# A build turn reordered: one instruction for two weighted planes, small steps placed between one-hots, transposing batches spaced out

## What was changed

`KWH` and `ph` change their layout so that the two planes of a group are next to each other, and one instruction with twice the elements makes both. `make_keys`, `rows_stats` and `rows_done` become steps placed one or two at a time behind the one-hots of successive groups, without `step`'s wait behind each: the wait comes a group later. The first turn's keys and the last turn's rows are made as before, in a row. Transposing batches 5 and 6 move from groups 9 and 10 to 10 and 11 (odd block), and from 22 and 23 to 23 and 24 (even block). ScalarE's square roots move from groups 5 and 16 to 7 and 18, its copy of the keys from 19 to 21, and TensorE's transposes of the keys from 17 to 19.

```diff
@@ -61,9 +61,10 @@
 TB = 8
 NTB = -(-NB // TB)
 PSC = 4096.0
-TRO = {0: 0, 2: 1, 4: 2, 6: 3, 8: 4, 9: 5, 10: 6}
-TRE = {13: 0, 15: 1, 17: 2, 19: 3, 21: 4, 22: 5, 23: 6}
+TRO = {0: 0, 2: 1, 4: 2, 6: 3, 8: 4, 10: 5, 11: 6}
+TRE = {13: 0, 15: 1, 17: 2, 19: 3, 21: 4, 23: 5, 24: 6}
 OHAT = {4: 0, 6: 1, 8: 2, 10: 3, 13: 4}
+ROWSAT = ((5, 6, 7, 13, 14, 15, 16), (16, 17, 18, 21, 22, 23, 24))
 OUTAT = {12: 0, 14: 1, 16: 2, 18: 3, 20: 4}
 ODDAT = {g: (6 * (g - 3) - max(0, g - 8), 6 * (g - 2) - max(0, g - 7)) for g in range(3, 12)}
@@ -188,7 +189,7 @@
         KL = sb("KL", [BN, 2, P], F32)
         KPF = sb("KPF", [P, 2 * BN + DT], F32)
         kl = sb("kl", [P, 2 * BN, 2], F16)
-        ph = sb("ph", [P, 2, DT, 2], F16)
+        ph = sb("ph", [P, DT, 2, 2], F16)
         lnst = sb("lnst", [BN, QG, 6], F32)
         lnmv = sb("lnmv", [BN, QG, 2], F32)
         lnsd = sb("lnsd", [BN, QG], F32)
@@ -224,7 +225,7 @@
             W = sb("W", [P, NB, BN], F32, lay0)
             KOH = sb("KOH", [P, OG * OG, K2], F16, lay0)
             LOH = sb("LOH", [P, OG * OG, P], F16, lay0)
-            KWH = sb("KWH", [P, 2, OG * OG, K2], F16, lay0)
+            KWH = sb("KWH", [P, OG * OG, 2, K2], F16, lay0)
             room = sb("room", [P, 1024], F32, lay0)
             ea = sb("ea", [P, 2, BT, D], F32, lay0)
             G = sb("G", [P, BT, D], F32, lay0)
@@ -579,6 +580,42 @@
                 step(e.tensor_copy(pidx[:, :], first_p[:, bass.ds(k + 1, 1)]))
                 e.sem_inc(key_made, 1)
+            def key_steps(k, g):
+                if g == 12:
+                    e.wait_ge(ks_in, 16 * (k + 1))
+                    step(e.tensor_copy(KF[:, 0, :], KS[:, :]), False)
+                elif g == 13:
+                    e.wait_ge(dve_step, key_at[0])
+                    step(e.tensor_scalar(KF[:, 1, :], KF[:, 0, :], 1.0 / BN, 0.5 / BN - 0.5, ALU.mult, ALU.add), False)
+                elif g == 14:
+                    e.wait_ge(dve_step, key_at[0])
+                    step(e.tensor_scalar(KF[:, 1, :], KF[:, 1, :], MAGIC, None, ALU.add), False)
+                elif g == 15:
+                    e.wait_ge(dve_step, key_at[0])
+                    step(e.tensor_scalar(KF[:, 1, :], KF[:, 1, :], MAGIC, None, ALU.subtract), False)
+                    step(e.tensor_scalar(KF[:, 2, :], iota_f[0:BN, :], ends[:, 0, bass.ds(k, 1)], float(NB), ALU.is_ge, ALU.mult), False)
+                elif g == 16:
+                    e.wait_ge(dve_step, key_at[0])
+                    step(e.scalar_tensor_tensor(KL[:, 1, :], KF[:, 1, :], -float(BN), KF[:, 0, :], ALU.mult, ALU.add), False)
+                elif g == 17:
+                    e.wait_ge(dve_step, key_at[0])
+                    step(e.tensor_tensor(KF[:, 1, :], KF[:, 1, :], KF[:, 2, :], ALU.add), False)
+                    step(e.tensor_scalar(KF[:, 0, :], iota_f[0:BN, :], ends[:, 1, bass.ds(k, 1)], FAR, ALU.is_ge, ALU.mult), False)
+                elif g == 18:
+                    e.wait_ge(dve_step, key_at[0])
+                    e.wait_ge(pw_in, 16 * (k + 1))
+                    step(e.tensor_tensor(KL[:, 0, :], KF[:, 1, :], KF[:, 0, :], ALU.add), False)
+                    step(e.tensor_copy(kidx[:, :], first_k[:, bass.ds(k + 1, 1)]), False)
+                    step(e.tensor_copy(pidx[:, :], first_p[:, bass.ds(k + 1, 1)]), False)
+                elif g == 19:
+                    e.wait_ge(dve_step, key_at[0])
+                    e.sem_inc(key_made, 1)
+                key_at[0] = st.now
+            key_at = [0]
             def dot_of(b, k):
                 e.wait_ge(ea_in[b], 16 * (k + 1))
@@ -591,30 +628,42 @@
                     step(ins, t > 0)
                 dotr(e.tensor_reduce(pac[:, b, :], ea[:, b, :, :], AX, ALU.add))
-            def rows_stats(i, b):
...
+            def rows_steps(i, b, n):
                 j = 2 * i + b
-                e.wait_ge(sd_ready, mvr.now)
-                step(e.reciprocal(lnrs[:, b:b + 1], lnsd[:, b:b + 1]))
-                step(e.tensor_scalar(at(XS, j), Z[:, b, :], lnmv[:, b, 0:1], lnrs[:, b:b + 1], ALU.subtract, ALU.mult))
+                acc = PS[0:BN, 6, 0:D] if b == 0 else PS[0:BN, 7, 320:320 + D]
                 row = XB[:, 0, bass.ds(j, 1), :].rearrange("p a d -> p (a d)")
-                step(e.tensor_scalar(row[:, 0:D], at(XS, j), XSC, None, ALU.mult))
-                x3r(e.scalar_tensor_tensor(row[:, D:2 * D], at(XS, j), XSC, row[:, 0:D], ALU.mult, ALU.subtract))
+                if n == 0:
+                    if b == 0:
+                        e.wait_ge(ow_used, LR * (i + 1))
+                    else:
+                        e.wait_ge(odd_done, i + 1)
+                    (evr, odr)[b](e.scalar_tensor_tensor(Z[:, b, :], acc, ci[:, bass.ds(j, 1)], at(XS, j), ALU.mult, ALU.add))
+                elif n == 1:
+                    e.wait_ge((even_taken, odd_taken)[b], (evr, odr)[b].now)
+                    step(e.bn_stats(lnst[:, b, :], Z[:, b, :]), False)
+                    row_at[b] = st.now
+                elif n == 2:
+                    e.wait_ge(dve_step, row_at[b])
+                    settled(e)
+                    mvr(e.bn_aggr(lnmv[:, b, :], lnst[:, b, :]))
+                elif n == 3:
+                    e.wait_ge(sd_ready, mvr.now)
+                    step(e.reciprocal(lnrs[:, b:b + 1], lnsd[:, b:b + 1]), False)
+                elif n == 4:
+                    e.wait_ge(dve_step, row_at[b])
+                    step(e.tensor_scalar(at(XS, j), Z[:, b, :], lnmv[:, b, 0:1], lnrs[:, b:b + 1], ALU.subtract, ALU.mult), False)
+                elif n == 5:
+                    e.wait_ge(dve_step, row_at[b])
+                    step(e.tensor_scalar(row[:, 0:D], at(XS, j), XSC, None, ALU.mult), False)
+                elif n == 6:
+                    e.wait_ge(dve_step, row_at[b])
+                    x3r(e.scalar_tensor_tensor(row[:, D:2 * D], at(XS, j), XSC, row[:, 0:D], ALU.mult, ALU.subtract))
+                if n in (3, 4, 5):
+                    row_at[b] = st.now
+            row_at = [0, 0]
             def one_hot(to, g, col, width):
@@ -629,18 +678,16 @@
                 t0, t1 = max(FT, OG * g), OG * (g + 1)
                 s0 = t0 % (OG * OG)
-                full = [P, t1 - t0, K2 // 2, 2]
-                hot = KOH[:, s0:s0 + t1 - t0, :].rearrange("p t (c s) -> p t c s", s=2)
-                for c in range(2):
-                    w = ph[:, c, t0 - FT:t1 - FT, :].unsqueeze(2).to_broadcast(full)
-                    ins = e.tensor_tensor(KWH[:, c, s0:s0 + t1 - t0, :].rearrange("p t (c s) -> p t c s", s=2), hot, w, ALU.mult)
-                return ins
+                n = t1 - t0
+                hot = KOH[:, s0:s0 + n, :].unsqueeze(2).to_broadcast([P, n, 2, K2])
+                w = ph[:, t0 - FT:t1 - FT, :, :].rearrange("p t a s -> p (t a) s").unsqueeze(2).to_broadcast([P, 2 * n, K2 // 2, 2])
+                return e.tensor_tensor(KWH[:, s0:s0 + n, :, :], hot, w, ALU.mult)
             def planes():
                 pf = KPF[:, 2 * BN:2 * BN + DT]
-                step(e.tensor_scalar(ph[:, 0, :, :], pf.unsqueeze(2).to_broadcast([P, DT, 2]), PSC, None, ALU.mult))
-                kpr(e.scalar_tensor_tensor(ph[:, 1, :, :], pf.unsqueeze(2).to_broadcast([P, DT, 2]), PSC, ph[:, 0, :, :],
+                step(e.tensor_scalar(ph[:, :, 0, :], pf.unsqueeze(2).to_broadcast([P, DT, 2]), PSC, None, ALU.mult))
+                kpr(e.scalar_tensor_tensor(ph[:, :, 1, :], pf.unsqueeze(2).to_broadcast([P, DT, 2]), PSC, ph[:, :, 0, :],
                                            ALU.mult, ALU.subtract))
                 e.wait_ge(kpf_used, kpr.now)
@@ -672,24 +719,20 @@
                         e.sem_inc(dlc_made, 1)
                     if g == 3 and not last:
                         dot_of(1, i + 1)
-                    if g == 5 and not first:
-                        rows_stats(i - 1, 0)
+                    if g in ROWSAT[0] and not first:
+                        rows_steps(i - 1, 0, ROWSAT[0].index(g))
+                    if g in ROWSAT[1] and not first:
+                        rows_steps(i - 1, 1, ROWSAT[1].index(g))
                     if g == 8:
                         planes()
                     if g in OHAT:
                         if OHAT[g] == 0:
                             e.wait_ge(sig_ready, 2 * i + 2)
                         weights_of_edges(i, OHAT[g])
-                    if g == 11 and not first:
-                        rows_done(i - 1, 0)
-                    if g == 15 and not last:
-                        make_keys(i + 1)
-                    if g == 16 and not first:
-                        rows_stats(i - 1, 1)
+                    if not last:
+                        key_steps(i + 1, g)
                     if g == 20 and not last:
                         dot_of(0, i + 1)
-                    if g == 22 and not first:
-                        rows_done(i - 1, 1)
             make_keys(0)
             build_turn(0, first=True)
@@ -697,8 +740,8 @@
```

(24 more changed lines are left out.)

## The computation

```python
# layer 0: msg = sigmoid(edge_attr @ ps_w.T) * (x * cj)[src]; h = segment_sum(msg, dst) * ci
x = _layernorm(x + _L0_gnn_ref(x, L0_gnn_ps_w, edge_attr_64, node_vec1, node_vec1_n2, src, dst), axis=-1)
x = _layernorm(x + _L1_gnn_ref(x, edge_index, ...), axis=-1)   # two mean aggregations
x = _layernorm(x + _L2_gnn_ref(x, edge_index, ...), axis=-1)   # mean aggregations, both directions
x = _layernorm(x + _L3_gnn_ref(x, ..., src, dst), axis=-1)     # one sum aggregation
```

## The kernel as it stood

| what | value |
|---|---|
| time, median of 3 runs | 2421.02 us (2409.02 to 2427.04) |
| profiled execution: time, span | 2427.41 us, 2425.8 us |
| TensorE matmul busy | 2056.0 us (85%) |
| VectorE busy | 1587.7 us (65%) |
| ScalarE busy | 1035.3 us (43%) |
| 900 to 1400 us: PE / DVE / ACT busy | 437.54 / 444.69 / 318.98 us of 500 |
| 900 to 1400 us: mean granted TensorE clock | 0.71 |
| 900 to 1400 us: transposes (L1452) waiting for ScalarE's L1281 | 31.1 us in 24 waits |
| 1850 to 2420 us: PE busy, granted clock | 553.63 us of 570, 0.99 |

### One profiled run, no edit

One profiled execution on the slowest core, in us unless ns is written; L12 is line 12 of the kernel. 1 busy time (PEld: TensorE's weight loads), 2 busy tenths in 40 slices (PEclk: granted clock), 3 DMA queues, 4 the chain that ended last, 5 costly groups with the idle time before them and its releaser, 6 DMA issues.

```text
span 2425.8 us, 58263 instructions
## 1 busy us (share of the span) xinstructions
PE 2056.0 (85%) x19090; PEld 1734.6 (72%) x19090; DVE 1587.7 (65%) x4597; ACT 1035.3 (43%) x2106; POOL 1060.5 (44%) x946
## 2 busy tenths in 40 slices
PE   1049778999999777899998887989999999999898
PEld 1048767888888777888888787885555555899555
DVE  6688899888888899988888888731123310143323
ACT  0036676666666677666666575640111100010111
POOL 4646777666666777766666666500000000000011
PEclk9996888666666899766668686669999999999999
DMA  4423444333333334333334242329888798877785
GB/s 115 113 47 117 127 122 135 111 111 112 112 111 110 116 114 133 113 112 112 111 112 137 87 136 87 92 85 337 271 271 271 247 306 287 272 240 212 249 282 150
DMA packets 235424, 387.22 MB, mean 160 GB/s; under 512 B 63091, under 2 KB 172170, under 8 KB 228585
## 3 DMA queue, kind: packets, MB, share of 16 engines
q1 hardware_dynamic: 202918, 352.42, 44.9%
q0 software_dynamic: 32448, 34.04, 6.9%
HBM read 299.84 MB, written 86.43 MB: 159 GB/s over the span
## 4 chain that ended last, share of the span: by engine, by line
PE 63%; DVE 19%; issue 8%; ACT 4%; DMA 2%; POOL 2%; DVEq 1%; SPq 0%; ACTq 0%; POOLq 0%
PE PS L1602 22%; PE PS L1461 14%; PE PS L1452 6%; PE PS L1473 6%; PE PS L1439 6%; PE PS L1442 4%; DVE OHW L652 3%; PE PS L1599 3%; DVE KWH L636 3%; DVE KOH L626 2%; DVE LOH L626 2%; PE PS L1547 2%; ACT pairs L1281 1%; DVE ea L589 1%; POOL G L896 1%
## 5 line engine op out<-in xcount | busy, mean ns | idle before, releaser
L896 POOL DMA_INDIRECT G<-y_dram,srcc x850 | 949.9, 1118 | 446.8 <-issue 280.2
L1252 ACT ACTIVATE pairs<-PS 128x500 fp8e4<-128x500 f32 (+1 forms) x650 | 396.6, 619 | 490.0 <-PE PS L1442 247.6
L1602 PE MATMUL PS<-ring,XB 125*128 125x500 fp8e4 (+1 forms) x2600 | 558.6, 370 | 2.3 <-DMA ring<-at_dram 2.3
L1439 PE MATMUL PS<-KOH,LOH 128*128 128x100 f16 x3125 | 443.7, 246 | 119.5 <-DVE KWH L636 71.9
L1461 PE MATMUL PS<-Y,W 125*125 125x64 f32 x2500 | 475.6, 363 | 0.0
L1461 PEld LDWEIGHTS PS<-Y,W 125*125 125x125 f32 x2500 | 455.0, 279 | 0.0
L1602 PEld LDWEIGHTS PS<-ring,XB 125*128 125x128 f16 x2600 | 255.9, 99 | 257.2 <-issue 9.3
L1439 PEld LDWEIGHTS PS<-KOH,LOH 128*128 128x128 f16 x3125 | 325.5, 128 | 146.1 <-issue 83.8
L984 POOL DMA_DIRECT2D out<-OUTS x12 | 15.9, 1324 | 833.0 <-DVE OUTS L851 778.2
L1281 ACT ACTIVATE pairs<-PS 125x1024 fp8e4<-125x1024 f32 (+1 forms) x350 | 327.1, 935 | 38.9 <-PE PS L1452 38.0
L1452 PE MATMUL PS<-ident_b,pairs 128*128 128x128 bf16 x2500 | 259.6, 261 | 96.1 <-ACT pairs L1281 93.6
(11 more groups left out here) (215 smaller groups left out, 1608.4 us busy)
## 6 DMA issues: line engine op xcount, KB each, us to landing
ring<-at_dram SPq DMA_DIRECT2D x240, 640.0 KB, 4.7
ea<-edge_attr SPq DMA_DIRECT2D x52, 1088.0 KB
at_dram<-pairs SPq DMA_DIRECT2D x50, 800.0 KB
a_dram<-pairs SPq DMA_DIRECT2D x50, 768.0 KB
ring<-a_dram SPq DMA_DIRECT2D x60, 640.0 KB, 4.4
G<-y_dram,srcc POOLq DMA_INDIRECT x850
ring<-at_dram SPq DMA_DIRECT2D x20, 320.0 KB, 2.9
a_dram<-pairs SPq DMA_DIRECT2D x50, 32.0 KB
```

The costliest lines, as they stand in the source:

```text
L896: e.indirect_dma_start(out=to, out_offset=None, in_=table, in_offset=bass.IndirectOffsetOnAxis(ap=index, axis=axis)).then_inc(s, 16)
L1252: e.activation(to, frm, ACT.Copy, scale=CSC, saturate=False).then_inc(cnt_out, 1)
L1439: ins = e.matmul(PS[:, g % 2, at], LOH[:, t, :], KOH[:, t, :], start=True, stop=True)
L1602: ins = e.matmul(sums, XB[:, PLANE[p], h, 0:P], at_unit[0:BN, s, 0:n, k, 0:BN], start=h == 0, stop=h == NB - 1)
```

## Expected

The build phase was taken to decide, with TensorE and a ScalarE-TensorE chain setting slow turns: 1 us from VectorE's saving plus 1 us from spaced batches, 2 us over 25 turns, make 50 us, so 2371 us, between 2300 and 2420.

## Timing with the edit

The edit cost 2.5% of the run time.

The changed kernel took 2477.06 us (median of 4 runs, 2475.3 to 2485.69) against 2424.03 us for the kernel before (4 runs), so it is slower. A run over 1.5% above the fastest of its kernel, as one of the four before (2449.22 us), counts as slow and is left out of the ratios, which compare means. Here the ratio is 1.0247, with a 95% interval of 1.019 to 1.0304. The profiled execution has a span of 2484.0 us, 58.2 us over the one before.

What follows compares the result with a forecast made beforehand.

Steps and rivals of the forecast that it cites:

- The two planes in one instruction, 0.58 us instead of 0.66: VectorE's two weighted planes of a group, 0.66 us from start to start, were estimated at 0.58 us as one instruction.
- About 3.5 us of VectorE a turn saved in all: VectorE's saving per turn: 1 us from planes, keys from 3.06 to 2.1 us, layer norms 1.5 us; together about 3.5 us.
- Of this, 1 us a turn reaches the end in slow turns: In slow turns much of VectorE's saving falls where it waits for TensorE anyway, so only 1 us was counted.
- Spaced batches bring 1 us a turn more: Spacing out the transposing batches lets group 24's products no longer wait for batch 5: 1 us more a turn.
- Shorter gaps may keep the clock up in more turns, for up to 10 us each: If shorter gaps keep the granted clock up in more turns, each gains up to 10 us, widening the range downwards.
- The way to the other side: VectorE waits for the later key copy, 2460 us: At the turn's end, new waits for ScalarE's later key copy lengthen TensorE's gaps: 1.5 us more a turn, 2460 us.

## Afterwards

### Why the prediction was wrong

It forecast 2371 us, between 2300 and 2420, with chances of 0.63 for faster and 0.08 for slower; 2477.06 us came.

**The main cause.** The change spreads the steps that make the next turn's keys over the groups, and so begins them behind group 12 instead of group 15. The first of them waits for the gather that fetches the keys, and GpSimd can't deliver it that early, because it stands behind 34 row gathers in GpSimd's queue. VectorE stood still for about 12 us in each turn (107.8 us in 9 waits between 900 and 1400 us). Four results show that this costs time. With the gather issued earlier, the changed kernel took 2454.55 us, where the kernel with the wait and the old batch places took 2485.05 us on the same chip. With the keys alone put back to group 15 it took 2439.45 us. The same wait put into the old kernel made it 1.2% slower (2459.51 us, with an interval from 0.2 to 2.2%). And with TensorE's clock kept up by added matmuls the earlier gather is worth 56 us (2384.48 against 2328.5 us). So the wait is about half of the loss at the clock that the kernel has, and with the clock up the gather's place is worth as much as the whole loss of 53 us.

**The other half is that the fast turns are gone.** In the profiles the 23 turns behind the first became 57 us longer together. Half of it, 28 us, is that the mean turn of 61.5 us is longer than the long turns before (60.2 us); the early gather takes this half away, with turns of 60.2 us. The other 29 us are the five turns of about 54.5 us that the old kernel had, at a mean clock of 0.87 to 0.91. The changed kernel has none, with the late gather or the early one (mean clock 0.65). Why they are gone is not shown. The fall of the clock at the turn's boundary does not need the wait. TensorE idles there in all these kernels, as 8 us of each show: in a long turn of the old kernel, in the changed kernel, and in the changed kernel with the early gather.

```profile
1239.00:1247.00 8.00, 4.02 (x59) 3.18 (x55) 7.62 (x20) 7.55 (x17) 6.27 (x6) 0.81 0.40 150
```

```profile
1230.00:1238.00 8.00, 3.73 (x61) 3.02 (x60) 7.65 (x20) 7.97 (x17) 6.32 (x6) 0.95 0.53 164
```

```profile
1208.00:1216.00 8.00, 3.71 (x52) 2.73 (x50) 6.83 (x15) 7.71 (x17) 6.47 (x6) 0.87 0.34 116
```

Behind each of the three the clock stayed at 0.5 for some 40 us. In a fast turn of the old kernel it fell too (TensorE was busy for 4.64 us of 8 from 890 to 898) and was back about 6 us later. That the low clock is what holds the turns of the changed kernel is shown by 144 unread matmuls a turn at the boundary: with the early gather they brought 2328.5 us, 4.5% below the old kernel, at a mean clock of 0.90. What decides whether the clock returns within a few microseconds or after about 41 is not settled, nor why the keys put back in a row (2439.45 us) beat spread keys with the early gather by 15 us; a wait of 0.8 us a turn for ScalarE's later key copy, which only the latter has, is a candidate that was not tried alone.

Point by point:

- *The two planes in one instruction, 0.58 us instead of 0.66.* Right: 0.59 us from start to start (1208.43 to 1209.02).
- *About 3.5 us of VectorE a turn saved in all.* Right in size: VectorE's busy time fell by 83 us, 3.3 us in each of 25 turns.
- *Of this, 1 us a turn reaches the end in slow turns.* This step failed. The sum counted what the key steps cost VectorE and never asked when their input lands. In the old profile the two gathers were issued at 1210.05 and 1211.55, and the keys were made at 1214.99: there was no slack of three groups, only some 1 us by the usual time to landing. A wait of 12 us came in place of the saved 3.3 us. And without the wait hardly anything of the saving came through, 0.3 us a turn and not 1: five long turns of the old kernel and five of the changed kernel with the early gather took 303.6 and 302.2 us, though VectorE (the third busy time in each row) was busy for 13.3 us less. It waited for TensorE's window products instead, 41.5 us against 29.5.

```profile
999.70:1303.30 303.60, 279.35 (x2600) 273.32 (x2601) 262.43 (x726) 190.62 (x378) 195.01 (x178) 0.65 0.37 111
```

```profile
1028.80:1331.00 302.20, 279.83 (x2613) 272.18 (x2611) 249.16 (x660) 191.05 (x381) 202.68 (x180) 0.65 0.39 112
```

- *Spaced batches bring 1 us a turn more.* Not seen: with the batches put back alone the kernel took 2485.05 us, 1.0231 of the old kernel, and as changed 1.0247; the intervals overlap almost entirely. The wait that they were to remove did shrink: between 900 and 1400 us TensorE's transposes waited 12.0 us for ScalarE as changed, and 35.8 us with the batches put back. But as changed its window products waited 16.8 us for ScalarE's copy of the weighted products (`W`), which is not in the other kernel's list.
- *Shorter gaps may keep the clock up in more turns, for up to 10 us each.* The gaps did not get shorter, and the fast turns went. Between 1230 and 1238 TensorE was busy for 3.73 us of 8, the clock fell, and the next 41 us ran at half speed. The Trainium skill describes this in "TensorE: Matmul & The Clock Gate", section "HAM oscillation — how this bites in real kernels": a wait in each pass of a loop throttles TensorE again each time, so that each pass starts cold. The trace agrees: a granted clock of 0.89 in the mean at 1234 to 1238 and 0.50 at 1242. A turn that gains the clock is also worth less than was counted: from start to start the old long turns took 60.2 us in the mean, and not the 64 us read off a stretch of 100 us, so it is 5.7 us.
- *The way to the other side: VectorE waits for the later key copy, 2460 us.* The side was right, the wait was another one. In the changed kernel the copy ends at 1232.13, before VectorE needs it at 1232.97. A wait for it shows in other variants: between 900 and 1400 us, 7.3 us in 9 turns with the early gather and 5.5 us in 7 with the batches put back.

### What to carry to other kernels

When a consumer is moved earlier in a software pipeline, look up when its input lands before counting what the consumer costs; a transfer that ended no wait may have had little slack, here some 1 us, and its neighbour in the queue already came late in six turns. Where a queue serves small urgent transfers behind bulk ones, move the urgent one up with its consumer, and look at which transfer is waited for next. Time saved on an engine that then waits for another is not saved, as with VectorE's 13.3 us in five turns. And where TensorE's clock falls once in each pass of a loop, ask what keeping it up would be worth: here 144 unread matmuls a turn were worth 93 to 126 us, more than all the VectorE work that the change saved.
